# Layer norm, recurrent layer and gated experts: another way through the first blocks, the transposes and the spread of the low-rank columns

### What is the reference?

```python
xn  = layernorm(x)                                   # x: [8, 4096, 1024]
# recurrent layer (inner width 2048, state 64)
xi, z = split(xn @ W_in);  proj = xi @ W_xp
delta = softplus(proj[..., :1]);  B = proj[..., 1:65] @ W_B;  C = proj[..., 65:] @ W_C
h_t = exp(-exp(A_log) * delta)_t * h_{t-1} + (B * xi)_t
s = ((C * h + D * xi) * silu(z)) @ W_out
# experts (4, top 2, shared Wi and Wo, low rank 4 in the first product)
w    = top-2 of softmax(xn @ Wg.T + bg)
base = xn @ Wi.T                                     # width 4096
low  = einsum('bsd,erd->bser', xn, A)
h_e  = relu(base + low_e @ B_e.T)
g    = silu(sum_e w_e * (h_e @ Wo.T))
out  = x + s * g
```

### What does the change do?

- Block 0 is loaded in two halves over the queues of SyncE and ScalarE, block 2 over ScalarE's. Blocks 0 to 2 are normalized by ScalarE, block 3 by VectorE; the copies from PSUM to `xnT` are shared by both.
- TensorE runs 26 products on a zeroed tile before the first transpose, and three after each block's.
- `wga` is loaded first. `Bst` is loaded once instead of twice, after four blocks of `WiT`, and scaled after the gating instead of before it. Blocks 4 and 5 of x are loaded, and `xnT` of step 0 is stored, only after the first group.
- From the second step on, the blocks are transposed by DMA from `xnb` into `xnT`; TensorE's transposes and ScalarE's copies are gone there. All four blocks are normalized during the groups, the store of `xnT` and the next loads of x are issued before the stores of g, and `gate` stands after the third product with `WoT` instead of the fourth.
- `prelude` spreads the low-rank columns with one product of 128 columns in place of four of 32; VectorE writes the columns four times.

```diff
-NORM_AT = {0: 0, 1: 1}
+NORM_AT = {0: 0, 1: 1, 3: 2, 5: 3}
...
+                def turn(b):
+                    s, k = divmod(b, 4)
+                    e.wait_ge(xn_done, b + 1)
+                    if s >= 2 and k == 0:
+                        e.wait_ge(xnT_out, 16 * (s - 1))
+                        e.wait_ge(base_mm, NG * (s - 1))
+                    v = xnT[s % 2].rearrange("p (kc t) -> p kc t", t=T)[:, :, k * 128:(k + 1) * 128]
+                    e.dma_start_transpose(out=v, in_=xnb[b % 2][:]).then_inc(xt_in[k], 16)
...
+                    e.dma_start(out=x0[0][:, 0:512], in_=x_d[0:128, 0:512]).then_inc(x_in[0], 16)
                     e.dma_start(out=cc[:], in_=cst_d).then_inc(cc_in, 16)
-                    for b in range(4):
-                        x_load(b)
+                    x_load(1)
                     e.dma_start(out=idb[:], in_=idb_d).then_inc(idb_in, 16)
+                    x_load(3)
...
+                e.wait_ge(base_mm, 1)
                 x_load(4)
                 x_load(5)
                 xnT_store(0)
                 for s in range(NS):
                     if s + 1 < NS:
-                        x_load(4 * (s + 1) + 2)
-                        x_load(4 * (s + 1) + 3)
+                        b = 4 * (s + 1)
+                        x_load(b + 2)
+                        turn(b)
+                        x_load(b + 3)
+                        turn(b + 1)
+                        turn(b + 2)
+                        turn(b + 3)
+                        if s + 2 < NS:
+                            x_load(b + 4)
+                            x_load(b + 5)
+                        xnT_store(s + 1)
...
-                e.wait_ge(x_in[2], 16)
-                wit_load(0)
-                wit_load(1)
                 e.dma_start(out=wga[:], in_=wga_d).then_inc(wga_in, 16)
-                for k in range(2, 6):
+                e.memset(u1[:, 0:T], 0.0).then_inc(warm_done, 1)
+                e.wait_ge(x_in[1], 16)
+                for k in range(4):
                     wit_load(k)
-                e.dma_start(out=Bst1[:], in_=bstk_d).then_inc(bst_in, 16)
                 e.dma_start(out=Bst2[:], in_=bstk_d).then_inc(bst_in, 16)
-                for k in range(6, 32):
+                for k in range(4, 32):
                     wit_load(k)
...
-                        for j in range(4):
-                            e.matmul(bank(b0)[32 * j:32 * j + 32, c], llm[:, b * 32:(b + 1) * 32],
-                                     idb[:], start=True, stop=True, tile_position=(0, 32 * j))
+                        e.matmul(bank(b0)[:, c], llm[:, b * 128:(b + 1) * 128], idb[:],
+                                 start=True, stop=True)
...
                         if s + 1 < NS:
-                            if u == 1:
-                                transpose(4 * (s + 1), 4)
-                                transpose(4 * (s + 1) + 1, 5)
-                            elif u == 2:
-                                transpose(4 * (s + 1) + 2, 6)
-                                transpose(4 * (s + 1) + 3, 7)
-                            elif u == 3:
+                            if u == 2:
                                 gate(s + 1, 0)
...
                 def norm(b):
-                    if b >= 2:
+                    if b >= 6:
+                        e.wait_ge(xt_in[(b - 2) % 4], 16 * ((b - 2) // 4))
+                    else:
                         e.wait_ge(tr_mm, b - 1)
...
-                e.wait_ge(bst_in, 32)
+                for b in range(4):
+                    stats(b)
+                first_columns(0, 0, 8)
                 norm(3)
+                first_columns(3, 0, 4)
+                gating(0, 4)
+                e.wait_ge(bst_in, 16)
                 e.wait_ge(cc_in, 16)
-                e.tensor_scalar(Bst1[:], Bst1[:], cc[:, 0:1], None, op0=ALU.mult)
+                step(e.tensor_scalar(Bst1[:], Bst2[:], cc[:, 0:1], None, op0=ALU.mult))
                 e.tensor_scalar(Bst2[:], Bst2[:], cc[:, 1:2], None, op0=ALU.mult).then_inc(bs_done, 1)
-                gating(0, 4)
```

More of the change, by code:

```diff
@@ L34 @@
 CB = (5, 7)
+WARM = 26
 WPRO_AT, DELTA_AT = 11, 13
 STAT_AT = {0: 0, 1: 1, 3: 2, 5: 3}
-NORM_AT = {0: 0, 1: 1}
+NORM_AT = {0: 0, 1: 1, 3: 2, 5: 3}
 def build_program():
@@ L97, in build_program @@
     gl = at("gl", 4 * GC, F32)
-    llm = at("llm", 4 * 32, BF16)
+    llm1 = at("llm1", 4 * 32, BF16)
+    llm = at("llm", 4 * 128, BF16)
     w1c = at("w1c", 4, BF16)
@@ L106, in build_program @@
     rstd = [at(f"rstd{i}", 4, F32) for i in range(2)]
+    nmn = at("nmn", 4, F32)
+    nmr = at("nmr", 4, F32)
     acl = at("acl", 4, F32)
@@ L190, in build_program @@
         xnT_out = sem("xnT_out")
+        x0b_in = sem("x0b_in")
+        xt_in = [sem(f"xt_in{i}") for i in range(4)]
         g_out = [sem(f"g_out{i}") for i in range(4)]
@@ L199, in build_program @@
         pre_mm, base_mm, l1_mm, l2_mm, dn_mm = sem("pre_mm"), sem("base_mm"), sem("l1_mm"), sem("l2_mm"), sem("dn_mm")
+        warm_done = sem("warm_done")
+        nmr_done = sem("nmr_done")
         fm_done, xz_done, bcr_done = sem("fm_done"), sem("xz_done"), sem("bcr_done")
@@ L226, in x_load @@
                         e.dma_start(out=xld[k % 2][:], in_=x_d[b * 128:(b + 1) * 128, :]).then_inc(x_in[k % 2], 16)
-                def xnT_store(s):
-                    e.wait_ge(fm_done, 4 * (s + 1))
+                def turn(b):
[6 more added lines that the diff above has]
+                    e.dma_start_transpose(out=v, in_=xnb[b % 2][:]).then_inc(xt_in[k], 16)
+                def xnT_store(s):
+                    if s == 0:
+                        e.wait_ge(fm_done, 5)
+                    else:
+                        for k in range(4):
+                            e.wait_ge(xt_in[k], 16 * s)
                     e.dma_start(out=xnT_d[s], in_=xnT[s % 2][:]).then_inc(xnT_out, 16)
@@ L270, in _ @@
                         g_store(8 * s + u)
[L271 to L275, removed]
                     for u in range(4, 8):
@@ L347, in _, with warm, transpose @@
             def _(e):
-                def transpose(b, bk):
-                    s = b // 4
+                def warm(n):
+                    for _ in range(n):
+                        e.matmul(bank(0), u1[:, 0:128], u1[:, 0:T], start=True, stop=True)
+                def transpose(b):
                     e.wait_ge(xn_done, b + 1)
-                    if s:
-                        e.wait_ge(v_done, NG * s)
-                    to = bank(bk).bitcast(BF16)
                     for kc in range(KC):
+                        to = bank(3 if b == 3 and kc >= 4 else 4 + b).bitcast(BF16)
                         i = e.transpose(to[:, kc * 128:(kc + 1) * 128],
@@ L436, in decay @@
                     i.then_inc(ar_mm, 1)
+                e.wait_ge(warm_done, 1)
+                warm(WARM)
                 e.wait_ge(idb_in, 16)
                 for b in range(4):
-                    transpose(b, 4 + b)
+                    transpose(b)
+                    warm(3)
                 gate(0, 4)
@@ L492, in _ @@
                                 e.wait_ge(v_done, NG * (s + 1))
-                                if s + 1 < NS:
-                                    e.wait_ge(fm_done, 4 * (s + 1) + u - 3)
-                                else:
+                                if s + 1 == NS:
                                     e.wait_ge(fold_done, KC)
@@ L586, in _, with fm, norm_first @@
             def _(e):
-                def fm(b):
-                    s = b // 4
+                def fm(b, k0, k1):
                     e.wait_ge(tr_mm, b + 1)
[L590 to L595, removed]
+                    v = xnT[0].rearrange("p (kc t) -> p kc t", t=T)[:, k0:k1, b * 128:(b + 1) * 128]
+                    src = bank(3 if k0 else 4 + b).bitcast(BF16).rearrange("p (kc t) -> p kc t", t=128)
+                    e.activation(v, src[:, k0:k1, :], AF.Copy).then_inc(fm_done, 1)
+                def norm_first(b):
+                    landed = [x_in[0], x_in[1], x_in[2]]
+                    e.wait_ge(landed[b], 16)
+                    if b == 0:
+                        e.wait_ge(x0b_in, 16)
+                    e.wait_ge(rs_done, b + 1)
+                    e.activation(nmr[:, b:b + 1], nmn[:, b:b + 1], AF.Identity,
+                                 scale=rstd[0][:, b:b + 1]).then_inc(nmr_done, 1)
+                    e.wait_ge(nmr_done, b + 1)
+                    if b >= 2:
+                        e.wait_ge(tr_mm, b - 1)
+                    e.activation(xnb[b % 2][:], x0[b][:], AF.Identity, bias=nmr[:, b:b + 1],
+                                 scale=rstd[0][:, b:b + 1]).then_inc(xn_done, 1)
                 def inv_std(b):
@@ L655, in carry @@
                     e.activation(hcar[:, c % MC:c % MC + 1], hb[c % 3][:, T - 1:T], AF.Copy).then_inc(hc_done, 1)
+                e.dma_start(out=x0[0][:, 512:1024], in_=x_d[0:128, 512:1024]).then_inc(x0b_in, 16)
```

(43 more changed lines are left out.)

### What does the profiler show before the change?

The page is one execution under the profiler, slowest core; times in us unless marked ns, Lnnn a source line. Parts: engine busy times, 40 slices in busy tenths (PEclk is TensorE's granted clock), DMA queues, the critical chain, the costliest instruction groups (busy, mean ns, idle before and its releaser), DMA issues.

```text
span 1770.4 us, 25993 instructions; the slowest of 8 cores (1765.7 to 1770.4 us)
## 1 busy us (share of the span) xinstructions
PE 1732.3 (98%) x9152; PEld 762.6 (43%) x9152; DVE 971.8 (55%) x1259; ACT 451.5 (26%) x703; POOL 47.3 (3%) x88
## 2 busy tenths in 40 slices
PE   3999999999999999999999999999999999999998
PEld 1344444444444444444444544444444444444443
DVE  3631732714506317327135077777868695959595
ACT  1222222222222222222222122232313131313130
POOL 5000000000000000000002100000000000000000
PEclk9999999999999999999999999999999999999999
DMA  9992021021021020210258771203040404040302
GB/s 176 181 176 78 24 72 36 13 84 36 13 78 31 19 78 25 74 34 13 72 114 160 125 149 71 97 32 136 1 167 1 167 1 167 1 154 14 119 25 96
DMA packets 46239, 137.63 MB, mean 78 GB/s; under 512 B 5536, under 2 KB 5664, under 8 KB 43040
## 3 DMA queue, kind: packets, MB, share of 16 engines
q1 hardware_dynamic: 30816, 100.79, 16.2%
q0 software_dynamic: 15296, 35.18, 12.4%
HBM read 129.18 MB, written 41.94 MB: 97 GB/s over the span
## 4 chain that ended last, share of the span: by engine, by line
PE 97%; DMA 2%; DVE 1%; issue 0%; POOL 0%; ACT 0%; SPq 0%; DVEq 0%; ACTq 0%; POOLq 0%
PE ps L545 26%; PE ps L512 25%; PE ps L469 25%; PE ps L578 12%; PE ps L391 2%; PE ps L556 2%; DMA Bst<-b_stk 1%; PE ps L417 1%; PE ps L355 1%; DMA gt<-x 0%; PE ps L405 0%; PE ps L434 0%; PE ps L426 0%; PE ps L380 0%; PE ps L369 0%; PE ps L382 0%
## 5 line engine op out<-in xcount | busy, mean ns | idle before, releaser
L545 PE MATMUL ps<-xnT,W_in 128*128 128x512 bf16 x2048 | 467.8, 380 | 0.0
L469 PE MATMUL ps<-xnT,WiT 128*128 128x512 bf16 x2048 | 466.4, 381 | 1.2 <-DVE vv L904 0.8
L512 PE MATMUL ps<-WoT,hw 128*128 128x512 bf16 x2048 | 450.0, 379 | 0.0
L512 PEld LDWEIGHTS ps<-WoT,hw 128*128 128x128 bf16 x2048 | 197.6, 98 | 234.2 <-issue 3.6
L469 PEld LDWEIGHTS ps<-xnT,WiT 128*128 128x128 bf16 x2048 | 191.9, 98 | 244.1 <-issue 31.2
L545 PEld LDWEIGHTS ps<-xnT,W_in 128*128 128x128 bf16 x2048 | 189.3, 98 | 238.8 <-issue 29.0
L898 DVE TENSOR_TENSOR hw<-u,w1r 128x2048 bf16<-128x2048 bf16 x64 | 78.4, 1225 | 318.2 <-ACT u L674 318.2
L578 PE MATMUL ps<-W_out,ych 128*128 128x512 bf16 x1024 | 223.5, 379 | 0.0
L674 ACT ACTIVATE u<-ps 128x2048 bf16<-128x2048 f32 x64 | 120.1, 1877 | 262.9 <-PE ps L391 262.9
L904 DVE SCALAR_TENSOR_TENSOR vv<-ps,w2r 128x2048 bf16<-128x2048 f32 x64 | 146.6, 2290 | 18.2 <-PE ps L391 17.9
L578 PEld LDWEIGHTS ps<-W_out,ych 128*128 128x128 bf16 x1024 | 100.2, 98 | 119.2
(11 more groups left out here) (87 smaller groups left out, 662.6 us busy)
## 6 DMA issues: line engine op xcount, KB each, us to landing
xnT<-xnT SPq DMA_DIRECT2D x16, 1024.0 KB, 6.0
g_scr<-gt SPq DMA_DIRECT2D x64, 256.0 KB, 2.0
gld<-g_scr SPq DMA_DIRECT2D x32, 512.0 KB, 3.8
xl<-x SPq DMA_DIRECT2D x32, 512.0 KB, 4.7
out<-xl SPq DMA_DIRECT2D x32, 512.0 KB, 2.9
xld<-x SPq DMA_DIRECT2D x30, 512.0 KB, 5.8
WiT<-wi_t POOLq DMA_DIRECT2D x32, 256.0 KB, 32.5
WoT<-wo_t POOLq DMA_DIRECT2D x8, 1024.0 KB, 78.2
```

The lines of the kernel that those rows point to most:

```text
L469: i = e.matmul(P[g % 2][:, j * 512:(j + 1) * 512], WiT[:, c:c + 128], x[:, kc * T:(kc + 1) * T], start=(kc == 0), stop=(kc == KC - 1))
L512: i = e.matmul(bank(u), hw[:, fc * T + p * 128:fc * T + (p + 1) * 128], WoT[:, h * 16384 + fc * 512:h * 16384 + (fc + 1) * 512], start=(fc ...
L545: i = e.matmul(bank(XZ[q % 3]), W_in[:, c:c + 128], x[:, kc * T:(kc + 1) * T], start=(kc == 0), stop=(kc == KC - 1))
```

### How long did it take before?

| what | value |
|---|---|
| time, median of 3 runs | 1771.23 us (1771.22 to 1771.84) |
| the profiled execution: its time, its span on the slowest core | 1771.94 us, 1770.4 us |
| TensorE busy | 1732.3 us, 98% of the span |
| VectorE, ScalarE, GpSimd busy | 971.8, 451.5, 47.3 us |
| first product with `WiT` starts (us from the start of the span) | 24.34 |
| VectorE waits for `Bst` (19.70 us), until | 36.71 |
| second group of products with `WiT` starts | 46.67 |
| first step ends: first product with `WiT` of the second step | 164.73 |
| busy share of the DMA engines in 48 to 125 us, 125 to 167 us | 1.05, 0.38 |
| blocks of x: issued, first, second landed | 1.44, 6.81, 9.12 us |

### What did the forecast say?

TensorE, busy 98% of the span, was taken as the bound, with the DMA engines limiting the start; 12.5 (transposes) + 3.5 (prelude) + 9 (start) = 25 us less gave 1746 us, range 1735 to 1758.

### What happened to the run time?

New time over old: 0.9956, so close to no change.

| | before | after |
|---|---|---|
| median of 5 runs | 1771.63 us | 1764.03 us (1763.11 to 1764.43) |
| ratio | | 0.9956, 95% interval 0.9941 to 0.997 |
| profiled execution: time, span on the slowest core | 1771.94, 1770.4 us | 1763.11, 1761.6 us |
| second group of products with `WiT` starts | 46.67 us | 30.87 us |
| step 1 starts (first product with `WiT`) | 164.57 us | 171.36 us |

The change is 7.6 us faster, where 25 us were forecast.

What follows compares the result with a forecast made beforehand.

Steps and rivals of the forecast that it cites:

- the transposes that leave TensorE: Steps 1 to 7: two sets of 16 transposes a step, 0.89 us each set, leave TensorE; 12.5 us gained.
- the shorter prelude: Prelude, four times in each of eight steps: one wide product, about 0.06 us, replaces four narrow, 0.17 us; about 3.5 us.
- the earlier start: First 50 us: without waits for `wga` and gating, second group starts some 18 us sooner; 8 to 10 us remain.
- the last `WoT` was forecast for some 135 us: First step's weight load: added transfers push the last `WoT` to some 135 us; TensorE would want it near 120.
- four DMA transposes, the store of the second `xnT` and blocks 8 and 9 move into this full stretch: DMA engines, full until about 126 us: these transfers, at 3.6 us for 1 MB, cost about 11 us.
- The way to a slower kernel that the prediction named: DMA transposes take 30 us a block; seven steps each lose some 10 us, about 1825 us; slower given 0.06.

### Why was the prediction wrong?

The forecast was a gain of 25 us: 12.5 for the transposes that leave TensorE, 3.5 for the shorter prelude, 9 for the earlier start. The gain measured is 7.6 us. The main cause is that the DMA transposes of step 1 stood beside the weight load for up to 59.9 us, so that TensorE waited 10.9 us for them at the gate of step 1; with the blocks of step 1 alone transposed by TensorE again, the kernel takes 13.3 us less.

**What removes work from TensorE: right for the transposes, too small for the prelude.** The prediction took 12.5 us for the transposes of seven steps and 3.5 us for the prelude. A step whose blocks are transposed by TensorE took 1.79 us more than one whose blocks are transposed by DMA (120.82 against 119.03 us); the forecast had 1.78. The prelude fell from 1.45 to 0.67 us, 0.78 us in each of eight steps or some 6.2 us: the sum had left out that the products beside the narrow ones run faster too. From the start of step 1 on the changed kernel gains 15.6 us.

**The start: the mechanism was right, the size too large.** The waits of 5.3 us for the gate's weights `wga` and 11.4 us for the gating went nearly as forecast (the second fell to 0.8), and the second group of products starts 15.8 us earlier (18 forecast). Of that, 8 to 10 us were to remain beyond the limit of the weight load. In the changed kernel with all transposes given back to TensorE, step 1 starts at 158.59 us instead of 164.57; 0.8 us of these 6.0 are the prelude's, so 5 us remain. That the last `WoT` was forecast for some 135 us and TensorE's last wait for it ended at 133.7 us there is luck: the 135 us held 11 us for transfers that this kernel does not move, on top of a load that was taken to end near 126 us and still moves packets after 130 us in the kernel before (the rows are below).

**The step that failed: "four DMA transposes, the store of the second `xnT` and blocks 8 and 9 move into this full stretch", priced at 3.6 us for 1 MB, about 11 us by which the weights end later.** The prediction took a transpose for so many bytes that push the weights back a little, and never asked when the transpose itself would land. The weights were hardly pushed back. Their queue ends in the same 5 us, 130 to 135, in the kernel before, in the changed kernel and in the one with all transposes on TensorE, in this order:

```profile
q0 software_dynamic: 10, 0.02, 2.4%
q0 software_dynamic: 20, 0.12, 11.8%
q0 software_dynamic: 19, 0.09, 8.7%
```

It was the transposes that were held up, and what came behind them: the loads of blocks 8 and 9 went out only at 122.80 us and the store at 135.90. The transposes' packets, about 256 bytes each, and the weights' packets take turns one for one: 460 and 459 packets in 20 us, 0.12 MB against 3.35 MB. So the transposes of step 1 land 21.7 to 59.9 us after their issue where they take 4.5 us in a quiet step; the gate of step 1, which TensorE cannot pass, waits 10.9 us, and the granted clock in the 17 us behind is 0.84. Given back to TensorE for step 1 alone, with the loads, the store and the gate in their old places, the kernel takes 1750.76 us, 13.3 us less than the change. That it is the packets and not the transposing was shown twice: plain copies in pieces of 256 bytes land just as late (40.0 us; in pieces of 2 KB, 10.9 us), and the transposes land in 21.3 to 28.6 us when the weights beside them come in shorter packets.

The Trainium skill, page "DMA: Bandwidth & Descriptors", section "Queues, rings and completion order", says that each DMA engine goes round its queues packet by packet; the equal counts of packets, as the profile counts them, agree.

That 1750.76 us is close to the forecast of 1746 us is luck in part. Measured against the kernel before on the same chip (1772.81 us) it is a gain of 22.1 us, made of 10.7 for six steps of transposes, 6.2 for the prelude and 5 for the start: the second is above its forecast, the third below.

Late transposes are also not the only way in which the moved transfers cost. With copies in pieces of 2 KB, or with `WoT` in pieces of 2 KB, the gate does not wait, and yet the kernel takes 1758.1 and 1765.66 us: the loads of blocks 8 and 9 and the store then go out earlier into the weight load, and TensorE waits 12.5 and 19.3 us for `WoT`.

**The way to a slower kernel that the prediction named** had the right form: transposes far below the rate of plain transfers, 30 us for a block, and every step waiting for them. It happened in the first step only: in the others a transpose lands in 4.5 us and no step waits. How near it was is shown by the transposes added alone to the kernel before: there VectorE waits 39.3 us for a buffer that a transpose still reads, and the kernel takes 1799.52 us, 1.6% slower. With the change that transpose, of block 5, landed at 82.9 us, 0.4 us before VectorE wanted its buffer. It was issued 15 us earlier and so ran beside the shorter packets of `WiT`. The two parts depend on each other, and a sum of terms, each priced alone, could not show it.

**What the first step lost, and what stays open.** Between the second group and the start of step 1 the changed kernel needs 22.6 us more than the kernel before. The windows of just this stretch, first before, then after, give length, TensorE's busy time and, third from the end, the granted clock:

```profile
46.67:164.57 117.90, 116.92 (x635) 51.07 (x634) 50.27 (x63) 32.15 (x38) 0.00 (x0) 0.98 0.83 158
30.87:171.36 140.49, 118.31 (x579) 50.27 (x589) 51.18 (x65) 28.43 (x34) 3.30 (x7) 0.91 0.89 162
```

TensorE is idle 22.2 us instead of 1.0, of which 10.9 are the gate's wait, 6.0 that for `WoT` and 1.2 that for `WiT`. It is also busy 1.4 us longer, though the transposes and the slower prelude that left should have given back 2.6: these 4 us are, by our estimate, the lower clock, 0.91 instead of 0.98. Another 2.4 us of idle time (0.8 before) are waits for `vv`, a result of VectorE. By the chain that ended last, VectorE was held up by a load of x that the change issues only after the first group:

```profile
29.55 8.37 DMA xld<-x
```

Two things were not run alone. The change moved the gate of step 1 ahead of a set of products with `WoT` (16 of them, 3.6 us in the kernel before) that could have run while it waited; and no run keeps the DMA transposes of step 1 with the loads, the store and the gate in their old places.

### What carries over to other kernels?

Before a transfer is moved into a stretch where another queue loads, divide both sides into packets, for its bytes alone say little. In these runs a transfer beside a full queue took at least its packets for each engine times the time of the other side's packet. An estimate for a transpose beside `WoT`: 256 KB in pieces of 256 bytes are 64 packets for each of 16 engines, and one packet of `WoT` took 0.68 us (98.1% of 16 engines in 20 us, 459 packets), 44 us together. Block 6's transpose landed 45.7 us after block 5's, behind which it stood in the queue (82.9 and 128.6 us). With copies in pieces of 2 KB the same working gives about 5 us, and 8.3 to 11.8 us were measured. Then follow the transfer to whoever needs it, or its source buffer, next, and to the transfers that stand behind it. A way of working that is right for the steady steps may be wrong for the first one; make the number of steps on the old way a parameter and time it.

### What did the runs show of the hardware that had not been expected?

- Two busy queues shared the DMA engines by packet and not by byte. In 90 to 110 us of four kernels the weights' queue and the other moved 459 and 460, 461 and 459, 394 and 401, 1488 and 1494 packets; in the third pair, with copies in pieces of 2 KB, these were 2.84 and 1.25 MB.
- A transposed packet took more of the engines than a copied one of the same size. In 90 to 110 us, 460 packets of the transposes took 12.6% of the engines' time and 459 of the 256-byte copies 4.3%, about 0.088 against 0.030 us each (share times 20 us times 16 engines, divided by the packets). In the quiet 200 to 220 us it is 0.036 against 0.020 us, first the transposes, then the copies:

```profile
q1 hardware_dynamic: 1622, 0.40, 18.3%
q1 hardware_dynamic: 1040, 0.26, 6.4%
```

  The time to landing did not differ so: over all 28 transfers of each kernel its median was 4.5 us for the transposes and 5.1 for the copies.

```profile
DMA to landing us min/median/max: 3.0/4.5/59.9
DMA to landing us min/median/max: 2.9/5.1/63.7
```

  The Trainium skill, page "Advanced Engine Details and Errata", section "X-Bar Transpose (TRN2)", says that transposing transfers are as fast as regular ones; by the time to landing these rows agree, by the engines' time for each packet they do not.
- With the transposes alone added, 973 packets of theirs took 98.5% of the engines' time in 130 to 140 us for 0.24 MB, when the weights had all but ended. Why they were slower there than in quiet steps was not tried.
